# Graph network kernel: the squares of x summed one group ahead instead of two, three engine orders to match, and a maximum with an accumulator

## The diff under test

VectorE sums the squares of group q + 1, no longer of q + 2, while it splits group q; the four links behind the root run together (`norm_links`) instead of being spread between sums and splits. For group 0 all four low parts come before the sums of group 2. ScalarE's squares, roots and high parts are put in the matching order, and the weights' high parts, which stood among the splits of the last two groups, now stand between the four high parts of group 15. TensorE turns rows 0 and 1 of group 0, multiplies row 0, turns rows 2 and 3, multiplies rows 1 and 2, and turns the first three rows of group 1 together. The maximum at the head of the links gets a second operation and an accumulator into a scratch element that nobody reads.

```diff
--- before.py
+++ after.py
@@ -349,7 +349,7 @@
         DEG_AT = slice(2 * T, 3 * T)
         RS_LINKS, DG_LINKS = 5, 10
 
-        AHEAD, LAG = 2, 3
+        LAG = 3
 
         BY_SIGNS = [0, T - 1]
         SIGNS_MIDDLE = 2 * K_KEEP - 1 - N
@@ -358,6 +358,7 @@
 
         HALVES = [slice(0, G // 2), slice(G // 2, G)]
         NH = len(HALVES)
+        HALF_TILES = [(0, 1), (2, 3)]
         SUMS = [slice(half.start * T, half.stop * T) for half in HALVES]
         WHOLE = slice(0, G * T)
 
@@ -562,14 +563,15 @@
 
 
             eng.wait_ge(const_set, 5)
-            for n in range(G):
-                turn_x(0, n)
+            turn_x(0, 0)
+            turn_x(0, 1)
             similarity(0)
+            turn_x(0, 2)
+            turn_x(0, 3)
             similarity(1)
-            turn_x(1, 0)
             similarity(2)
-            turn_x(1, 1)
-            turn_x(1, 2)
+            for b in range(LAG):
+                turn_x(1, b)
             for n in range(LAG, NB):
                 similarity(n)
                 if n + LAG + 1 < NB:
@@ -1009,29 +1011,29 @@
             square(1, 0)
             root(0, SUMS[1])
             split_hi(0, 0)
+            split_hi(0, 1)
             square(1, 1)
-            split_hi(0, 1)
+            split_hi(0, 2)
             root(1)
-            for q in range(NGA):
-                more = q + AHEAD < NGA
-                if more:
-                    square(q + AHEAD, 0)
-                if q > 0:
-                    split_hi(q - 1, 3)
-                if more:
-                    square(q + AHEAD, 1)
-                if q > 0:
-                    split_hi(q, 0)
-                if not more:
-                    split_w_hi(q - NGA + AHEAD, (0, 1))
-                if q > 0:
-                    split_hi(q, 1)
-                if not more:
-                    split_w_hi(q - NGA + AHEAD, (2, 3))
+            split_hi(0, 3)
+            square(2, 0)
+            square(2, 1)
+            split_hi(1, 0)
+            root(2)
+            split_hi(1, 1)
+            split_hi(1, 2)
+            for q in range(2, NGA - 1):
+                square(q + 1, 0)
+                split_hi(q - 1, 3)
+                square(q + 1, 1)
+                split_hi(q, 0)
+                root(q + 1)
+                split_hi(q, 1)
                 split_hi(q, 2)
-                if more:
-                    root(q + AHEAD)
-            split_hi(NGA - 1, 3)
+            split_hi(NGA - 2, 3)
+            for b in range(G):
+                split_w_hi(b // 2, HALF_TILES[b % 2])
+                split_hi(NGA - 1, b)
             split_w_hi(2, range(T))
 
             eng.wait_ge(sim_done, NB)
@@ -1413,7 +1415,7 @@
 
                 if k == 0:
                     eng.wait_ge(ss_done, c.stop * NH // (G * T) + NH * q)
-                    ins = eng.tensor_scalar(ssm[:, c], ss[:, c], 1e-24, None, ALU.max)
+                    ins = eng.tensor_scalar(ssm[:, c], ss[:, c], 1e-24, None, ALU.max, ALU.add, accum_out=unused[:, 0:1])
                 elif k == 1:
                     eng.wait_ge(rs_sqrt, roots_before(q, c) + 1)
                     ins = eng.reciprocal(rs[:, 1, c], rs[:, 0, c])
@@ -1438,42 +1440,35 @@
                                   ALU.subtract).then_inc(xnlo_done, 1)
 
 
-            def sums_ahead(q, h):
-                if q < NGA:
-                    sum_squares(q, h)
-
-            def norm_ahead(q, k):
-                if q < NGA:
-                    norm_step(q, k)
+            def norm_links(q, c=WHOLE):
+                for k in range(1, RS_LINKS):
+                    norm_step(q, k, c)
 
             for h in range(NH):
                 sum_squares(0, h)
-                for k in range(RS_LINKS):
-                    norm_step(0, k, SUMS[h])
+                norm_step(0, 0, SUMS[h])
+                norm_links(0, SUMS[h])
+            split_lo(0, 0)
             sum_squares(1, 0)
-            split_lo(0, 0)
+            split_lo(0, 1)
             sum_squares(1, 1)
             norm_step(1, 0)
-            split_lo(0, 1)
-            norm_step(1, 1)
-            for q in range(NGA):
-                norm_ahead(q + AHEAD - 1, 2)
-                sums_ahead(q + AHEAD, 0)
-                norm_ahead(q + AHEAD - 1, 3)
-                if q > 0:
-                    split_lo(q - 1, 2)
-                norm_ahead(q + AHEAD - 1, 4)
-                sums_ahead(q + AHEAD, 1)
-                if q > 0:
+            split_lo(0, 2)
+            norm_links(1)
+            split_lo(0, 3)
+            for q in range(1, NGA - 1):
+                sum_squares(q + 1, 0)
+                if q > 1:
                     split_lo(q - 1, 3)
-                if q > 0:
-                    split_lo(q, 0)
-                norm_ahead(q + AHEAD, 0)
-                if q > 0:
-                    split_lo(q, 1)
-                norm_ahead(q + AHEAD, 1)
-            split_lo(NGA - 1, 2)
-            split_lo(NGA - 1, 3)
+                sum_squares(q + 1, 1)
+                norm_step(q + 1, 0)
+                split_lo(q, 0)
+                norm_links(q + 1)
+                split_lo(q, 1)
+                split_lo(q, 2)
+            split_lo(NGA - 2, 3)
+            for b in range(G):
+                split_lo(NGA - 1, b)
 
             links, last = [0], {}
```

## What the kernel has to compute

```python
# x: 64 samples x 128 nodes x 512 features, float32; inside, xn is (512, 64, 128)
x_norm = xn / jnp.maximum(jnp.linalg.norm(xn, axis=-1, keepdims=True), 1e-12)
mean_sim = jnp.einsum('nbl,mbl->nm', x_norm, x_norm) / B      # 512 x 512, over all 64 samples
_, idx = jax.lax.top_k(mean_sim, k + 1)                        # k = 153
...                                                            # keep k neighbours, normalise by degrees: An
xw = jnp.einsum('nbl,lo->nbo', xn, weight)
out = jnp.einsum('sd,sbl->dbl', An, xw) + bias
# then: x = layernorm(x + out), two adj layers and a two-kernel attention layer, each with its own layernorm
```

## Where the time went without the edit

| what | value |
|---|---|
| time, median of 3 runs | 304.64 us |
| the profiled execution's own time | 305.8 us |
| its span, slowest core (core 4) | 303.4 us |
| TensorE matmul busy | 268.2 us (88%) |
| VectorE busy | 224.5 us (74%) |
| ScalarE busy | 176.9 us (58%) |
| GpSimd busy | 141.2 us (47%) |
| granted TensorE clock, 20 to 30 us / 30 to 40 us / 40 to 110 us | 0.76 / 0.89 / 1.00 |
| last transpose of x starts | 114.7 us |
| low part of row 2 of group 0 starts | 25.50 us |
| start to next start on VectorE: a sum, a low part | 1.13, 0.60 us |
| from a sum's start to the start of the root behind it, e.g. 18.21 less 16.76 us | 1.45 us |
| a root on ScalarE | 0.21 us |
| from one row's transposes to the next one's, e.g. 40.04 less 38.57 us | 1.47 us |

### One profiled run, no edit

One profiled execution on the slowest core, in us unless ns is written; L12 is line 12 of the kernel. 1 busy time (PEld: TensorE's weight loads), 2 busy tenths in 40 slices (PEclk: granted clock), 3 DMA queues, 4 the chain that ended last, 5 costly groups with the idle time before them and its releaser, 6 DMA issues.

```text
span 303.4 us, 5748 instructions; the slowest of 8 cores (298.5 to 303.4 us)
## 1 busy us (share of the span) xinstructions
PE 268.2 (88%) x2088; PEld 181.2 (60%) x2088; DVE 224.5 (74%) x567; ACT 176.9 (58%) x382; POOL 141.2 (47%) x194
## 2 busy tenths in 40 slices
PE   0285999999999999999998799989999999988960
PEld 0153777777777777999766345453467544637420
DVE  0697889989998941796887988956984873465864
ACT  1544676677667575791678748764973522442433
POOL 2255677787776687716794873244001130013001
PEclk9996899999999999999999999999999999997996
DMA  5999444554564404003400000000000000000303
GB/s 120 341 293 274 153 145 156 218 185 138 194 201 162 138 2 140 2 2 96 185 0 3 0 3 0 1 0 2 0 2 1 2 0 0 2 0 2 138 0 138
DMA packets 7579, 26.12 MB, mean 86 GB/s; under 512 B 896, under 2 KB 1024, under 8 KB 5632
## 3 DMA queue, kind: packets, MB, share of 16 engines
q1 hardware_dynamic: 7552, 25.76, 26.0%
HBM read 23.66 MB, written 2.10 MB: 85 GB/s over the span
## 4 chain that ended last, share of the span: by engine, by line
PE 67%; DVE 19%; ACT 7%; issue 3%; DMA 2%; DVEq 0%; ACTq 0%
PE bank L540 12%; PE bank L532 9%; PE bank L519 8%; PE bank L521 8%; PE bank L520 8%; PE bank L542 7%; PE bank L545 7%; PE bank L543 5%; DVE ss L1408 3%; DMA h_sb<-x_turned 2%; DVE arena L1899 2%; ACT arena L1197 1%; ACT arena L1224 1%; ACT t_sb L984 1%; DVE arena L1891 1%
## 5 line engine op out<-in xcount | busy, mean ns | idle before, releaser
L540 PE MATMUL bank<-arena 128*128 128x512 f16 (+3 forms) x256 | 71.8, 306 | 3.6 <-DVE arena L1437 3.6
L995 ACT ACTIVATE arena<-bank 128x512 f16<-128x512 f32 x64 | 38.0, 594 | 29.0 <-PE bank L532 29.0
L542 PE MATMUL bank<-arena 128*128 128x384 f16 (+1 forms) x192 | 53.7, 280 | 0.0
L545 PE MATMUL bank<-arena 128*128 128x384 f16 (+1 forms) x192 | 53.6, 279 | 0.0
L532 PE MATMUL bank<-ident,y_f 128*128 128x128 f32 x256 | 40.9, 288 | 14.3 <-POOL y_f L2185 14.3
L1408 DVE TENSOR_REDUCE ss<-t_sb 128x8 f32<-128x1024 f32 x32 | 38.9, 1215 | 15.6 <-ACT t_sb L984 15.6
L543 PE MATMUL bank<-arena 128*128 128x128 f16 x256 | 50.1, 222 | 0.0
L1437 DVE TENSOR_TENSOR arena<-bank,arena 128x512 f16<-128x512 f32 x64 | 42.5, 681 | 7.2 <-ACT arena L995 7.2
L532 PEld LDWEIGHTS bank<-ident,y_f 128*128 128x128 f32 x256 | 31.9, 149 | 15.2 <-issue 13.1
L519 PE MATMUL bank<-arena 128*128 128x512 f16 (+1 forms) x100 | 31.2, 328 | 2.7 <-DVE arena L1891 1.6
L543 PEld LDWEIGHTS bank<-arena 128*128 128x128 f16 x256 | 25.5, 100 | 13.5 <-issue 1.8
(11 more groups left out here) (305 smaller groups left out, 658.1 us busy)
## 6 DMA issues: line engine op xcount, KB each, us to landing
o_sb<-x_turned SPq DMA_DIRECT2D x3, 1024.0 KB, 7.3
t<-x_turned SPq DMA_DIRECT2D x3, 1024.0 KB, 5.6
wg_both<-x_turned SPq DMA_DIRECT2D x3, 1024.0 KB, 4.9
wl_both<-x_turned SPq DMA_DIRECT2D x3, 1024.0 KB, 4.8
h_sb<-x_turned SPq DMA_DIRECT2D x3, 1024.0 KB, 4.8
arena<-x_own SPq DMA_DIRECT2D x2, 1024.0 KB, 7.8
h_sb<-x_turned SPq DMA_DIRECT2D x2, 512.0 KB, 7.8
o_sb<-L_gnn_W_grav SPq DMA_DIRECT2D x1, 1024.0 KB, 5.3
```

Of the source, the lines that this page charges most:

```text
L540: last = eng.matmul(S_BANK[t][:, r], hi[:, c], hi[:, r], start=first, stop=False)
L542: eng.matmul(S_BANK[t][:, off], hi[:, c], lo[:, off], start=False, stop=False)
L545: last = eng.matmul(S_BANK[t][:, off], lo[:, c], hi[:, off], start=False, stop=False)
L995: eng.activation(xn_part(q, HI, b), XT_BANK[n % len(XT_BANK)][:, :], ACT.Copy).then_inc(xnhi_done, 1)
```

## Measured

The edit saved 2.4% of the run time.

The changed kernel took 297.54 us (median of 4 runs, 296.43 to 297.77) against 304.86 us for the kernel before in the same session: a ratio of 0.9755, with a 95% interval of 0.9723 to 0.9787, so 7.3 us less. The predicted time was 299.0 us. One of the four runs of the kernel before took 346.76 us, with one die at a lower granted clock; it stands in the median of 304.86 us (304.64 us without it), and not in the ratio.

The account below looks back on a forecast made before the run. TensorE was taken to bound the stream from about 30 us, at 5.88 us a group, after starving in the opening. Opening gain 5.5 to 7 us, weight tiles cost 0.5; 304.6 less 5.6 is 299.0 us, range 296.5 to 303.5.

Parts of the forecast that it names:

- two groups' sums: Stream's opening: VectorE puts these ahead of row 2 of group 0's low part, so TensorE stands 3.59 us.
- The first part of the sum: Opening: row 0 of group 1 enters its similarity at 25.3 to 27.0 us instead of 32.53, 5.5 to 7 us less.
- the half clock: TensorE after its opening wait: a 128x512 product takes 0.59 us, against 0.38 at 32.53 us.
- The size of the whole: Whole kernel: the gain mostly reaches the end, 304.6 less 5.6 is 299.0 us.
- The deduction: End of the stream: eight weight tiles put between four high parts cost 0.5 us.
- The loop: ScalarE and VectorE, one root to the next: 5.64 us together, just under TensorE's 5.88 us.
- The way to the other side: Loop: the maximum still stalls 0.8 us, a group takes about 6.4 us, ending at 306 us; no separate chance given.
- its term: Opening: the accumulator cuts two maxima beside GpSimd's work from 0.99 and 0.98 us to an estimated 0.2 us.

## Looking back

### Why the prediction was right, and where it was off

**Main cause.** The kernel gains because VectorE no longer sums the squares of a later group before it splits the rows that TensorE waits for (a row is one of the 64 samples, a group four of them, and a split gives the high and the low part that TensorE multiplies). The low part of row 2 of group 0 starts at 18.95 us instead of 25.50, and TensorE starts row 4, the first row of group 1, at 25.56 us instead of 32.53. That is 7.0 us on the two slowest cores: 6.6 us by the change, and 0.4 us because the first load landed sooner on the second of them. The same 7.0 us are there behind the stream (the copies of the diagonal blocks start at 112.2 us instead of 119.2). With the order changed and the accumulator left out the kernel took 298.9 us against 305.1: 6.2 us are the order's. Not all of it is the two rows of group 0: with only their splits put ahead in the opening, two groups ahead kept and the accumulator in, the kernel took 299.6 us, 3.1 us less than with the accumulator alone (302.6 us). The other 2.1 us go with the rest of the order: the low part of row 4 no longer stands behind the sums of group 3 (TensorE waited 1.79 us for it there), and of this 1.0 us shows at row 4 and 0.7 us later in the stream. In front of row 2's low part stood three sums over half a group each, two of group 2 and one of group 3, a little less than the "two groups' sums" of the prediction.

**The first part of the sum: right.** The prediction had row 4 at 25.3 to 27.0 us, and it came at 25.56. It counted TensorE's 3.59 us gap and the half clock behind it. Both are there, and they can be set apart: with TensorE kept busy through the gap by transposes that nobody reads, and nothing else changed, row 4 came 2.8 us earlier on the slowest core, so that much of its 6.6 us (21.9 to 15.3 us after the first maximum) is clock. Over the eight cores the clock is 2.0 us of 5.9 in the mean, as some of them got the full clock back sooner (from row 3 to row 4 it is 1.47 us on core 0 of the kernel before and 2.51 us on core 4, the slowest). The granted clock from 20 to 30 us went from 0.76 to 1.00. The Trainium skill (TensorE: Matmul & The Clock Gate, "What's actually happening") names 1.2 GHz for an idle array and 2.4 GHz for a busy one; the traces agree: from a 128x512 product to the next start it is 0.43 us behind the gap (30.02 to 30.45) and 0.22 us without it (25.56 to 25.78).

**The size of the whole: somewhat low.** The sum took 5.6 us where 7.3 came. It had 5.5 to 7 us for the opening and took off 0.5 us for the weight tiles put among the last high parts, which leaves 5.0 to 6.5; which point of the opening's range gives 5.6 it does not say. The deduction was mis-sized: the last transposes start at 107.8 us instead of 114.7, and the copies behind the stream are 7.0 us earlier, as much as row 4, so the tiles cost nothing. The opening gave 6.6 us, near the upper end. And a term is missing: 0.6 to 0.7 us were won behind the stream, where nothing was changed, so the time saved does not all lie in the stream's 115 us. In the kernels with the accumulator VectorE loses 0.14 us instead of 0.51 behind a branch at 157 us, whatever their order, and from the copies of the diagonal blocks to the end they take 0.6 us less; how the accumulator does that is open. The 7.3 us also hold some luck of the first load, 0.4 us on the profiled cores.

**The loop: right for this kernel.** The way from one root to the next through ScalarE and VectorE, estimated at 5.64 us, was to stay under TensorE's 5.88 us for a group. The maxima stand 5.88 us apart from 34.73 us to the end, and TensorE has no gap behind 25 us. Just before, from 29.07 to 34.73 us, two maxima were 5.66 us apart, close to the estimate; but VectorE was never idle between them, so these 5.66 us are its whole list of work and do not test the loop by itself. VectorE is busy for 19.04 of 20 us, so there was indeed little to spare.

**The way to the other side: the mechanism is real, its place was wrong.** The prediction feared that the maximum would stall inside the one-ahead loop. Without the accumulator that loop still had maxima of at most 0.27 us behind group 0. In the changed kernel's trace the next maximum comes 0.2 us after GpSimd's four multiplications (59.89 us plus 4.03 is 63.92, the maximum 64.12). It is the two-ahead loop of the kernel before that can fall into it. There GpSimd's first three multiplications of a group take 3.22 us instead of 3.04, with a gap of 0.2 us before the third. In the kernel before, GpSimd's and VectorE's rows:

```profile
46.76 3.22 POOL L2185 TENSOR_TENSOR y_f<-h_sb,rs 128x512 f32<-128x512 f32 x3 [1.19 <-DVE rs L1429]
50.41 1.04 POOL L2185 TENSOR_TENSOR y_f<-h_sb,rs 128x512 f32<-128x512 f32 x1 [0.43 <-PE bank L532]
```

```profile
48.92 0.16 DVE L1416 TENSOR_SCALAR ssm<-ss 128x16 f32<-128x16 f32 x1
```

The third multiplication starts at 48.94 us (46.76 plus 3.22 less 1.04), 0.02 us behind the maximum. That the gap comes from TensorE's pace is argued: the trace has GpSimd wait 0.43 us for TensorE's transposes before the fourth multiplication, and on the cores where TensorE waited for VectorE in every group the three took 3.04 us. When rows 2 and 3 were split earlier, without the accumulator, three of eight cores were caught: each maximum 0.90 us and each link behind it 0.72 us, 6.55 us for a group and 308.3 us in all. The accumulator took that to 299.6 us. When the gap was only filled with transposes, all cores were caught, and the kernel took 310.4 us.

**The accumulator: smaller than its term, and not needed with this order.** The prediction gave the accumulator both long maxima of the opening, 0.8 us each. Of the two the order alone takes one away (0.25 us in its place). Alone in the kernel before the accumulator gave 2.5 us (302.6 against 305.1); beside the new order 1.4 us (298.9 to 297.5), where the intervals of the two ratios overlap (0.9783 to 0.9816 and 0.9723 to 0.9787). In the traces that pair differs by 0.1 us at row 4 (mean of eight cores) and 0.6 us behind the stream.

**TensorE's own order.** The prediction followed it through together with the rest and gave it no price. It is no part of the gain: with the old one back the kernel took 296.9 us, and row 4 came 0.5 us earlier in the mean of the eight cores (14.7 us after the first maximum against 15.2).

### What to carry to other kernels

In the opening of a pipeline put what the waiting engine needs ahead of work for later groups, and count the clock as well as the gap: here 3.6 us of waiting cost 1.3 to 2.8 us more, by core, at half speed behind it. Before giving a pipeline a head start, ask which engine it will press: a loop that just keeps up may do so only because its short instructions fall into gaps of another engine, and a head start can move them out of these. Where small VectorE instructions run beside GpSimd, read their longest duration and not only their mean, on every core; a form that isn't held (here a maximum with an accumulator whose value nobody uses, 0.17 us, and 0.08 us for VectorE's instruction that reads it out) costs little. And compare the part of the kernel that the change does not touch as well: here 0.6 us were there.

### What the runs showed of the hardware

- The stream of the two-ahead order with rows 2 and 3 split earlier, without the accumulator, has two stable ways to run, by core and not by kernel: 5.88 us a group with maxima of 0.16 us, or 6.55 us with maxima of 0.90 us. With the same code five cores took the first and three the second, and the slowest core made the time (304.6 to 305.6 us against 297.2 to 300.4). The catch holds itself: GpSimd starts its three multiplications 0.2 us after VectorE's last link (37.98 after 37.75), so they stand at the same place behind it each time, and the next maximum (40.16) meets the third (to 41.02). All eight cores of the kernel before took the first way, and all eight took the second when only TensorE's gap was filled.
- A maximum over 8 or 16 elements per partition takes 0.16 to 0.17 us, up to 0.99 us beside a GpSimd multiplication of 1.04 us. With an accumulator it took at most 0.17 us in all runs, beside the same multiplications.
- The kernels with this accumulator lose 0.14 us and those without it 0.51 us behind a branch of VectorE some 60 us after the last maximum, whatever the order of the stream. The cause is not known.
